# Second expert weights resident in SBUF with register-addressed matmuls, exponent rows in float32, and a reordered prologue

## The edit

- `w2` of all eight experts (2 MB) is loaded once, in two transfers, into `w2_s`. `back` addresses it with a register. The expert numbers of up to six tiles are packed as base-8 digits, times 512, into one word (`words`, four of them); TensorE reads the four words once and gets each tile's offset by a shift and a mask.
- SyncE fetches only `w1` for each tile, and waits for `h_ps` (the hidden product) of the tile four before, not for `f_ps`.
- `seg_l` and `seg_r` are float32, made of `rows`, one copy of the bank, by ScalarE (two heads), VectorE (two heads) and GpSimd (`seg_l`). The chain of bfloat16 parts is gone.
- The gates' products of all four groups run ahead of the cumulated sums; the first convolution's inputs and taps come later; the read keys go to three banks.
- `late_k` is filled by one transfer ahead of the loop, and all of `ecum` too.
- Several tiles share memory with others.

```diff
+            for k in range(2):
+                at = slice(k * E * HC * D // 2, (k + 1) * E * HC * D // 2)
+                sp.dma_start(w2_s[:, at], w2[:, at]).then_inc(load_w2, 16)
...
-            def load_experts(j):
+            def load_w1(j):
                 e = sp.value_load(te[0:1, j:j + 1], min_val=0, max_val=E - 1)
                 sp.dma_start(w1_t[:, j % 4, :], w1[bass.ds(e, 1), :, :]...).then_inc(w_loaded[j % 4], 16)
-                sp.dma_start(w2_t[:, j % 4, :], w2[:, bass.ds(e * (HC * D), HC * D)]).then_inc(w_loaded[j % 4], 16)
...
+            load_w1(2)
+            load_w1(3)
+            sp.wait_ge(ec_stored, 16)
-            def rows_of(n):
+            for n in range(3):
                 at = slice(n * GP, min((n + 1) * GP, LATE * P))
                 for half in range(2):
                     sp.dma_start(ecum[half * HD:(half + 1) * HD, :, at], ...).then_inc(ecum_in[n], 16)
+            sp.dma_start(late_k[:], bc(ec_rows...[:, LATE * P:].unsqueeze(0), [P, NH, LATE_TOKENS])).then_inc(late_in, 16)
             for j in range(4, NJ):
-                sp.wait_ge(f_ps, j - 3)
-                load_experts(j)
-                if j == 5:
-                    rows_of(2)
-                if j in ROWS_AT:
-                    late_rows(ROWS_AT.index(j))
+                sp.wait_ge(h_ps, j - 3)
+                load_w1(j)
...
# TensorE
-            pe.wait_ge(z_done, 1)
-            gates(2)
-            conv_inputs(0, 0, 6)
+            for g in range(2, NG):
+                pe.wait_ge(z_done, g - 1)
+                gates(g)
...
-            pe.wait_ge(z_done, 2)
-            gates(3)
-            conv_inputs(0, 1, 7)
+            for g in range(2):
+                read_keys(g)
...
             def hidden(j):
-                pe.wait_ge(w_loaded[j % 4], 32 * (j // 4 + 1))
+                pe.wait_ge(w_loaded[j % 4], 16 * (j // 4 + 1))
                 pe.wait_ge(xgT_done, j + 1)
+                expert[j] = pe.snap((word[j // WORD] >> 3 * (j % WORD)) & (E - 1) * HID, min_val=0, max_val=(E - 1) * HID)
...
             def back(j):
-                    ins = mm(bank[3][:, 0:D], hT[:, j % 2, h, :], w2_t[:, j % 4, h * D:(h + 1) * D],
+                    ins = mm(bank[3][:, 0:D], hT[:, j % 2, h, :], w2_s[:, bass.ds(expert[j] + h * D, D)],
                              start=(h == 0), stop=(h == HC - 1))
...
+            pe.wait_ge(words_done, 1)
+            word = [pe.value_load(words[0:1, k:k + 1], min_val=0, max_val=(E ** WORD - 1) * HID) for k in range(WORDS)]
...
+            for h in range(2):
+                pe.wait_ge(v_done, h + 1)
+                conv_inputs(0, h, 6 + h)
             log_decays(1)
...
# ScalarE
+            for h in range(2):
+                a(seg_r[:, :, h, :], rows..., ACT.Identity, scale=end_h[:, 1, h:h + 1],
+                  bias=end_h[:, 0, h:h + 1]).then_inc(seg_act, 1)
...
# GpSimd
+            g.tensor_scalar(seg_l, rows, end_s[:, 0:1], end_s[:, 1:2], ALU.mult, ALU.add).then_inc(seg_pool, 1)
...
# VectorE
+            route(v.scalar_tensor_tensor(out=at, in0=te_f[:], scalar=float(E - 1), in1=powers..., op0=ALU.min, op1=ALU.mult))
...
-            v.scalar_tensor_tensor(out=less[:], in0=part[:, 0, :], scalar=later[:, 0:1], in1=bank[2], ...)
+            route(v.tensor_reduce(word_f[:], te_w[:], AX.X, ALU.add))
...
+            v.tensor_copy(words[:], word_f[:]).then_inc(words_done, 1)
+            v.tensor_copy(rows, bank[2]).then_inc(rows_copied, 1)
...
-            v.scalar_tensor_tensor(out=part[:, 0, :], in0=part[:, 1, :], scalar=later[:, 1:2], in1=less[:], ...)
-            v.tensor_scalar(seg_l[:], part[:, 0, :], end_s[:, 0:1], end_s[:, 1:2], ALU.mult, ALU.add)
-            for h in range(NH):
+            for h in (2, 3):
                 v.tensor_scalar(seg_r[:, :, h, :], rows..., end_h[:, 1, h:h + 1], end_h[:, 0, h:h + 1], ...)
...
-            conv_taps(0, 0)
             dve.wait_ge(inv_ps, 1)
             v.tensor_copy(tok_f[:, 0:2, :]..., bank[3][:, 0:2 * NJ]).then_inc(tok_step, 1)
...
+            conv_taps(0, 0)
             conv_taps(0, 1)
```

More of the change, by code:

```diff
@@ L73 @@
 KEYS_AT = {3: 11, 6: 12, 8: 13, 9: 14, 10: 15}
-ROWS_AT = (6, 8, 10, 12, 14)
 QUAD = (0, 1, 4, 5)
+KEY_BANK = (6, 7, 2, 2)
+WORD = 6
+WORDS = (NJ + WORD - 1) // WORD
 BY_D = (14, 15)
@@ L154, in mamba_moe @@
         L = sb("L", [P, NT * NH, P])
+        seg_r = L[:, (NT - 4) * NH:, :].rearrange("p (k h) t -> p k h t", h=NH)
         r_y = sb("r_y", [P, 8 * NT * E])
@@ L162, in mamba_moe @@
         n_e = sb("n_e", [P, 8, E])
-        tiles_cmp = sb("tiles_cmp", [P, E, NT])
-        te_cmp = sb("te_cmp", [P, NJ, E])
         te_f = sb("te_f", [P, NJ])
         te = sb("te", [P, NJ], I32)
+        powers = sb("powers", [P, WORDS, WORD])
+        te_w = sb("te_w", [P, WORDS, WORD])
+        word_f = sb("word_f", [P, WORDS])
+        words = sb("words", [P, WORDS], I32)
         slot_f = sb("slot_f", [P, NT])
@@ L184, in mamba_moe @@
         x_w = sb("x_w", [P, 4, DI])
+        wT = x_w[:, 0, :].rearrange("p (h d) -> p h d", h=2)
+        w_bc = x_w[:, 1, 0:D]
         state = sb("state", [P, 2, DI])
+        decay, decay_h = (state[:, 0, k * NT * NH:(k + 1) * NT * NH] for k in range(2))
         state_d = sb("state_d", [P, DI])
         yo = sb("yo", [P, 2, 2, P])
+        tiles_cmp = yo[:, 0, 0, :].rearrange("p (e t) -> p e t", e=E)
+        te_cmp = yo[:, 1, :, :].rearrange("p h t -> p (h t)")[:, 0:NJ * E].rearrange("p (j e) -> p j e", e=E)
         xg = sb("xg", [P, 4, D])
@@ L191, in mamba_moe @@
         hT = sb("hT", [P, 2, HC, P])
+        rows, seg_l = (hT[:, k, :, :].rearrange("p c t -> p (c t)") for k in range(2))
         f_t = sb("f_t", [P, 4, D])
+        decay_8 = f_t[:].rearrange("p a d -> p (a d)").rearrange("p (k c) -> p k c", c=8)
         f_all = L[:, 0:NT, :]
@@ L218, in mamba_moe @@
         a_exp, abs_done, e_done, log_decay_done = sem("a_exp"), sem("abs_done"), sem("e_done"), sem("log_decay_done")
-        cum_ps, cum_exp, ecT_done, rows_ps, part_done, less_done, parts_done, ends_done, seg_done = (
-            sem(n) for n in ("cum_ps", "cum_exp", "ecT_done", "rows_ps", "part_done", "less_done", "parts_done", "ends_done", "seg_done"))
+        cum_ps, cum_exp, ecT_done, rows_ps, rows_copied, ends_done, seg_act, seg_dve, seg_pool = (
+            sem(n) for n in ("cum_ps", "cum_exp", "ecT_done", "rows_ps", "rows_copied", "ends_done", "seg_act", "seg_dve", "seg_pool"))
         seg_ps, L_done = sem("seg_ps"), sem("L_done")
@@ L228, in mamba_moe @@
         w_loaded = [sem(f"w_loaded{i}") for i in range(4)]
+        load_w2, powers_ready, words_done = sem("load_w2"), sem("powers_ready"), sem("words_done")
         scattered = [sem(f"scattered{i}") for i in range(4)]
@@ L279, in _ @@
             sp.dma_start(wo[:].rearrange("p c d -> p (c d)"), w_out).then_inc(load_wo, 16)
-            def load_experts(j):
+            for k in range(2):
+                at = slice(k * E * HC * D // 2, (k + 1) * E * HC * D // 2)
+                sp.dma_start(w2_s[:, at], w2[:, at]).then_inc(load_w2, 16)
+            def load_w1(j):
                 e = sp.value_load(te[0:1, j:j + 1], min_val=0, max_val=E - 1)
-                sp.dma_start(w1_t[:, j % 4, :], w1[bass.ds(e, 1), :, :].rearrange("e p n -> p (e n)"))\
-                    .then_inc(w_loaded[j % 4], 16)
-                sp.dma_start(w2_t[:, j % 4, :], w2[:, bass.ds(e * (HC * D), HC * D)]).then_inc(w_loaded[j % 4], 16)
+                sp.dma_start(w1_t[:, j % 4, :], w1[bass.ds(e, 1), :, :].rearrange("e p n -> p (e n)")).then_inc(w_loaded[j % 4], 16)
             sp.wait_ge(te_done, 1)
-            for j in range(2):
-                load_experts(j)
+            load_w1(0)
+            load_w1(1)
             sp.wait_ge(ecT_done, 1)
             sp.dma_start(ec_rows, ecT[:]).then_inc(ec_stored, 16)
+            load_w1(2)
+            load_w1(3)
+            sp.wait_ge(ec_stored, 16)
             ec_heads = ec_rows.rearrange("(q b n) t -> b q (n t)", q=2, b=2)
-            def rows_of(n):
+            for n in range(3):
                 at = slice(n * GP, min((n + 1) * GP, LATE * P))
@@ L299, in rows_of @@
                                  bc(ec_heads[half, :, at].unsqueeze(0), [HD, 2, at.stop - at.start])).then_inc(ecum_in[n], 16)
[L301 to L310, removed]
-            for j in range(4, NJ):
-                sp.wait_ge(f_ps, j - 3)
-                load_experts(j)
-                if j == 5:
-                    rows_of(2)
-                if j in ROWS_AT:
-                    late_rows(ROWS_AT.index(j))
+            sp.dma_start(late_k[:], bc(ec_rows.rearrange("(h n) t -> h (n t)", h=NH)[:, LATE * P:].unsqueeze(0),
+                                       [P, NH, LATE_TOKENS])).then_inc(late_in, 16)
+            for j in range(4, NJ):
+                sp.wait_ge(h_ps, j - 3)
+                load_w1(j)
             for k in range(4):
@@ L411, in _ @@
             pe.wait_ge(w_bc_done, 1)
```

(101 more changed lines are left out.)

30 lines of the change are left out of this document (7 added, 23 removed).

## What the kernel has to compute

```python
xn = layernorm(x)
# s: Mamba-like layer on xn
xr   = xn * rsqrt(mean(xn*xn) + 1e-6) * norm_w
z, x_ssm, B, C, dt_raw = split(xr @ in_proj_w.T)       # 256, 256, 128, 128, 4
x_conv = silu(causal_conv4(x_ssm) + conv_b)
dt = softplus(dt_raw + dt_bias);  dA = exp(-exp(A_log) * dt)
h  = h * dA_t + (dt*x_heads)_t B_t ;  y_t = h C_t       # 4 heads x 64, state 128
y  = (y + D * x_heads) * silu(z)
s  = xn + y @ out_proj_w.T
# g: top-1 mixture of experts on xn
e  = argmax(xn @ Wg + bg)                               # 8 experts
g  = silu(gelu(xn @ W1[e]) @ W2[e])                     # 128 -> 512 -> 128
out = x + s * g
```

## The kernel as it stood

| quantity | value |
|---|---|
| median of 3 runs | 161.32 us (159.16 to 165.41) |
| the profiled execution | 158.88 us, span 157.2 us |
| mean granted TensorE clock | 0.973 |
| PE, DVE, ACT, POOL busy | 85%, 69%, 52%, 44% of the span |
| DMA over the span | 22.97 MB, mean 146 GB/s |
| chain that ended last | PE 43%, DMA 26%, DVE 20%, ACT 4%, issue 4% |
| longest part of it | DMA `w_t<-w` 18% |
| `w_t<-w` | 46 transfers of 256 KB, 4.8 us each to landing |
| `late_k<-ec_rows` | 5 transfers of 256 KB, 10.9 us each to landing |

### Its profile

How to read it: one execution, slowest core, us unless ns; L and a number is a source line. 1 busy time by engine, 2 the same in 40 slices (tenths; PEclk the granted TensorE clock), 3 DMA queues, 4 the chain that set the end, 5 groups by cost and what they waited for, 6 DMA issues and landing times.

```text
span 157.2 us, 3070 instructions
## 1 busy us (share of the span) xinstructions
PE 133.1 (85%) x987; PEld 103.1 (66%) x987; DVE 108.8 (69%) x319; ACT 81.0 (52%) x198; POOL 69.3 (44%) x97
## 2 busy tenths in 40 slices
PE   6999979468959989958997998639999997999990
PEld 2459526123347888837895878529898986987870
DVE  0886895999555977474579385630887976698873
ACT  3198474878969855425362553222635845381400
POOL 7647992002760575706373535440655525162000
PEclk9999999999999999999999999975899999999997
DMA  4900005938921477495648582683446550016344
GB/s 128 320 0 2 0 0 208 306 120 202 255 59 21 149 225 229 71 320 165 242 119 269 145 233 76 131 290 122 154 120 181 187 170 32 17 38 192 80 133 133
DMA packets 18880, 22.97 MB, mean 146 GB/s; under 512 B 2064, under 2 KB 11344, under 8 KB 18864
## 3 DMA queue, kind: packets, MB, share of 16 engines
q1 hardware_dynamic: 15008, 17.66, 37.2%
q0 software_dynamic: 1744, 4.07, 9.0%
q10 hardware_dynamic: 2112, 1.05, 2.4%
HBM read 19.13 MB, written 3.64 MB: 145 GB/s over the span
## 4 chain that ended last, share of the span: by engine, by line
PE 43%; DMA 26%; DVE 20%; ACT 4%; issue 4%; SPq 2%; DVEq 0%; POOLq 0%
DMA w_t<-w 18%; PE pair_a L446 9%; PE bank L455 9%; DMA xg<-xn_rows,tok_in 5%; DMA xs<-x 3%; PE bank L503 3%; PE pair_b L486 2%; PE pair_a L389 2%; PE bank L357 2%; DVE cv L1117 2%; DVE L L1146 2%; PE bank L499 2%; PE bank L351 2%; DVE bn L896 2%; PE pair_b L542 2%
## 5 line engine op out<-in xcount | busy, mean ns | idle before, releaser
L854 POOL DMA_INDIRECT f_rows<-f_t,tok_out x23 | 23.2, 1010 | 45.8 <-ACT f_t L718 45.8
L849 POOL DMA_INDIRECT xg<-xn_rows,tok_in x23 | 23.4, 1016 | 21.2 <-DVE tok_out L1132 13.5
L446 PE MATMUL pair_a<-xgT,w_t 128*128 128x128 f32 x184 | 26.1, 287 | 5.0 <-DMA w_t<-w 4.5
L446 PEld LDWEIGHTS pair_a<-xgT,w_t 128*128 128x128 f32 x184 | 23.6, 197 | 9.6 <-DMA w_t<-w 6.8
L455 PE MATMUL bank<-w_t,hT 128*128 128x128 f32 x184 | 26.3, 287 | 0.0
L455 PEld LDWEIGHTS bank<-w_t,hT 128*128 128x128 f32 x184 | 23.3, 198 | 1.9 <-issue 1.9
L711 ACT ACTIVATE hT<-pair_a 128x512 f32<-128x512 f32 x23 | 13.7, 596 | 18.0 <-PE pair_a L446 17.9
L1117 DVE SCALAR_TENSOR_TENSOR cv<-bank,half_w,cv 128x384 f32<-128x384 f32 (+3 forms) x30 | 19.3, 643 | 4.2 <-ACT cv L667 3.4
L707 ACT ACTIVATE xgT<-pair_a 128x128 f32<-128x128 f32 x23 | 6.3, 277 | 26.2 <-PE pair_a L440 26.2
L1146 DVE TENSOR_TENSOR L<-L,pair_b 128x512 f32<-128x512 f32 x15 | 10.3, 685 | 13.7 <-PE pair_b L475 13.6
L701 ACT ACTIVATE x_w<-x_dt,sm 128x64 f32<-128x64 f32 x60 | 15.8, 342 | 0.4 <-DVE x_dt L1139 0.4
(11 more groups left out here) (212 smaller groups left out, 263.0 us busy)
## 6 DMA issues: line engine op xcount, KB each, us to landing
w_t<-w SPq DMA_DIRECT2D x46, 256.0 KB, 4.8
late_k<-ec_rows SPq DMA_DIRECT2D x5, 256.0 KB, 10.9
xn_rows<-xn POOLq DMA_DIRECT2D x1, 1024.0 KB, 7.1
ecum<-ec_rows SPq DMA_DIRECT2D x4, 256.0 KB, 5.9
out<-xn SPq DMA_DIRECT2D x4, 256.0 KB, 2.2
xs<-x SPq DMA_DIRECT2D x2, 256.0 KB, 3.8
xs<-x ACTq DMA_DIRECT2D x2, 256.0 KB, 4.3
L<-f_rows SPq DMA_DIRECT2D x2, 256.0 KB, 4.1
```

The costliest lines, as they stand in the source:

```text
L446: ins = mm(bank[j % 2][:, h * P:(h + 1) * P], w1_t[:, j % 4, h * P:(h + 1) * P], xgT[:, j % 3, :], start=True, stop=True)
L849: g.indirect_dma_start(xg[:, j % 4, :], None, xn_rows, bass.IndirectOffsetOnAxis(tok_in[:, j:j + 1], 0))\
L854: g.indirect_dma_start(f_rows, bass.IndirectOffsetOnAxis(tok_out[:, j:j + 1], 0), f_t[:, j % 4, :], None)\
```

## Forecast, written ahead of the run

The prediction took TensorE to set the pace from about 45 us on, losing time to weight and gather waits. Gains of 8.7 us less 2.8 us for registers gave 161.3 - 5.9 = 155.4 us, range 149.5 to 163.5 us.

## Measured

The edit saved 6.7% of the run time.

The kernel after takes 149.85 us (median of 4 runs, 148.07 to 150.01), the kernel before, timed beside it, 163.12 us (159.16 to 165.41). The ratio is 0.9335, 95% interval 0.9201 to 0.9468: faster. Ratios leave out slow runs and medians do not, so a ratio need not be the quotient of two medians. The profiled executions are 148.07 us after (span 146.3 us) and 158.88 us before (span 157.2 us), 10.9 us apart in span. The mean granted TensorE clock went from 0.973 to 0.994.

A forecast was written before the change was run, and what follows sets the result against it.

The forecast's parts named there:

- 23 of 46 weight transfers and the five late ones leave the loop: In the expert tiles' loop, TensorE's five waits for weights, 4.5 us, were all counted as gone.
- Gather waits: TensorE's four waits for gathered tokens, 5.8 us; about 1.5 us of them counted as gone.
- The clock: A 20 us stretch at granted clock 0.83 after idle waits, loss about 3.4 us; half, 1.7 us, counted as gained.
- Prologue: Before the loop: earlier token lists and no chain of parts, against longer float32 decay products and other work; 1 us gained.
- Registers on TensorE: Shift, mask and four addresses for each of 23 tiles, 16.6 us if all exposed; a sixth, 2.8 us, counted as lost.
- The strongest way to the slower side: Register work fully exposed between TensorE's short matmuls: 161.3 - 8.7 + 16.6 = 169 us; slower by over 2% had chance 0.20.

## Review

### Why the prediction came out as it did

The direction was right, 155.4 us was 5.5 us above the measured 149.85 us, and the range (149.5 to 163.5) held it by 0.35 us. Several terms were mis-sized, one had the wrong sign, and one cause was named too broadly. Three of the errors (gathers, clock, registers) made the forecast too slow by about 8.8 us together, and one (the prologue) too fast by 3.2 us. Net that is 5.6 us, next to the 5.5 us that the forecast was off; so close an agreement is luck, since it started from 161.3 us and the kernel before measured 163.12 us in the end.

**Main cause.** The gain comes from five transfers of 256 KB, the late chunks' rows, leaving the loop, where they stood in one queue ahead of the expert weights and took 10.9 us each. With that one part alone put into the kernel before, the loop (first to last second product of the tiles) goes from 88.2 to 75.1 us, as long as with the whole change (75.2 us), and the kernel takes 151.6 us where the one before takes 159.6 us on that chip. In the profiled executions its span is 147.8 us against 157.2 us before and 146.3 us with the whole change: 9.4 of the 10.9 us. The other 1.5 us are the start of the loop, 53.9 us with that part alone and 52.3 us with all of the change. Keeping the second weights on the chip gives nothing beside it: fetched for each tile again, with the late rows ahead, the kernel takes 149.74 us against 149.85.

**23 of 46 weight transfers and the five late ones leave the loop: 4.5 us of weight waits gone.** The size was right, the credit was not. The step took both removals together and did not ask which one counted. With late rows and second weights both back the time is 162.26 us; with the second weights alone 149.74; with the late rows alone 153.33. With either alone no product waits for a weight; only the two together make TensorE wait for weights, 6.1 us in four waits. How they do it is read from the trace of the kernel before and was not tried apart: behind a late transfer the DMA engines are half idle at 71 GB/s, and with 512 KB for each tile the weights behind it come too late.

**Gather waits: 1.5 us counted of 5.8.** All 5.8 us went, 4.0 us of them in the loop and 1.8 us at the first gather, ahead of it. A gather lands in 3.3 us at the median after, 6.6 before. GpSimd issues it, and SyncE the late rows; still, with only the late rows put back, two gathers of the chain took 9.0 and 9.1 us, and the longest with the whole change took 6.9. The Trainium skill states in "DMA: Bandwidth & Descriptors", section "Issuing engines are not separate DMA queues", that transfers from different engines run on the same 16 DMA engines and interleave. The trace agrees, by these gathers.

**The clock: half of 3.4 us counted.** All of it went. The loop after has a granted clock of 1.00 from end to end, and a stretch at 0.83 returns in the kernel that has both back. Before, it fell to 0.50 between 104 and 105 us, after a wait of 2.1 us for a gather and within one of 1.7 us for a weight, and came back at 111 us; so with those waits gone there was no reason to keep half.

**Prologue: 1 us gained.** It failed. The first second product of a tile starts at 52.3 us and not at 50.1: 2.2 us lost. The token lists do come earlier, and the first gather is issued at 35.3 and not at 38.2 us. But behind that the prologue got longer at two places. One is the decay matrices. In the trace of before, one stage of decay products, from its first product to the exponential that reads it:

```profile
34.88 0.39 PE L431 MATMUL pair_a<-seg_r,seg_l 32*128 32x512 bf16 x2
...
35.85 1.02 ACT L691 ACTIVATE L<-pair_a 128x1024 f32<-128x1024 f32 x1 [1.36 <-PE pair_a L433]
```

and in that of after:

```profile
35.24 0.70 PE L426 MATMUL pair_a<-L,hT 32*128 32x512 f32 x2
...
36.95 1.02 ACT L691 ACTIVATE L<-pair_a 128x1024 f32<-128x1024 f32 x1 [0.83 <-PE pair_a L428]
```

0.97 us became 1.71 in float32. From the first stage's exponential to the fourth's it is 10.1 us before and 12.5 us after: 1.3 us more in the first step, where 1.96 us of the first convolution's products now stand, then 0.7 and 0.3 us. A step of VectorE's convolution waits for a result of ScalarE that stands behind the first exponential of the fourth stage.

The other is VectorE's order. In before, and then in after:

```profile
42.40 1.92 DVE L1117 SCALAR_TENSOR_TENSOR cv<-bank,half_w,cv 128x384 f32<-128x384 f32 x3
...
45.47 0.46 PE L440 MATMUL pair_a<-ident,xg 128*128 128x128 f32 x2 [1.79 <-DMA xg<-xn_rows,tok_in]
...
46.18 0.42 DVE L1139 TENSOR_TENSOR x_dt<-bank,sm 128x256 f32<-128x256 f32 x1 [1.87 <-PE bank L467]
```

```profile
45.49 0.41 PE L435 MATMUL pair_a<-ident,xg 128*128 128x128 f32 x2
46.78 0.41 PE L466 MATMUL bank<-ident,cv 128*128 128x128 f32 x2 [0.88 <-DVE cv L1211]
...
46.55 1.92 DVE L1121 SCALAR_TENSOR_TENSOR cv<-bank,half_w,cv 128x384 f32<-128x384 f32 x3
...
48.38 0.41 DVE L1142 TENSOR_TENSOR x_dt<-bank,sm 128x256 f32<-128x256 f32 x1
```

The first gathered tokens are transposed at the same time in both, at 45.5 us; before, TensorE had waited 1.8 us for them. All of the 2.2 us is lost behind this point: 1.0 us until the convolution's result is there, which is the decay matrices' delay, and 1.2 us because VectorE makes `x_dt` behind 1.92 us of convolution taps that in before it had done while the gather was on its way. This split is read from the two traces; it was not tried with a kernel. The earlier gathers still pay: with the late rows ahead in the old prologue, TensorE waits 4.0 us for the first gathers and the loop begins at 53.9 us.

**Registers on TensorE: 2.8 us, a sixth of 16.6.** They cost about nothing. The kernel with constant addresses takes 149.65 us against 149.85, and its loop is 75.0 us long against 75.2. The work is in the trace: 92 operations of 46 ns and 42 of 36 ns on TensorE's queue, 92 x 0.046 + 42 x 0.036 = 5.7 us. As taking it out changes nothing, it most likely runs while products already queued keep the array busy. The strongest way to the slower side, 169 us, rested on this being exposed, and falls with it; its price for an address, SyncE's 0.18 us between two issues, was four times too high besides.

**The sum by the traces.** In the loop TensorE no longer waits 4.5 us for weights and 4.0 us for gathers, and it is idle for 8.7 us less. It is busy for 4.3 us less with the same products, of which the clock's 3.4 us are the larger part and the rest stays open. Together that is the loop's 13.0 us. Less 2.2 us of prologue it is 10.8 us, and the spans differ by 10.9 us. The medians differ by 13.3 us, since the profiled execution of before, 158.88 us, was its fastest and lies 4.2 us under its median, and that of after 1.8 us under its own.

### What to carry to other kernels

When two streams share a queue, look first at the one that moves few bytes per microsecond, and not at the one that moves the most: taking 1.25 MB of slow transfers out of the loop gave all that there was to gain in it, and 6 MB of second weights added nothing. The costs did not add, though: with both put back the kernel took 162.26 us, and taking out the second weights alone brought it to 153.33, the late rows alone to 149.74. What a part is worth depends on which others are there. Look for transfers whose time to landing is far above that of others of their size, and ask what stands behind them. A transfer moved ahead of a loop must still not meet the loop's first loads: the same move cost 3.8 us at the loop's start where the late rows and the first gathers were both issued 3 us later. And address arithmetic on TensorE's registers, 5.7 us of it, cost nothing that could be measured here, where products are queued ahead of it.

### What the runs showed of the hardware

- Transfers of 256 KB in rows of 512 bytes, all partitions reading the same few rows, took 10.9 us at the median, and weights of the same size 3.3 us beside no such transfer. The Trainium skill, "DMA: Bandwidth & Descriptors", section "Specifications", puts the smallest transfer for line rate at 512 bytes or more. These rows stand at that limit, and this case's traces show 71 GB/s at a DMA share of 0.48 while one such transfer is on its way, and 230 GB/s at 0.88 with five of them issued one right behind another. The measurement decides: 512 bytes was not enough for this pattern. What of it is the rows' length is open; 1280 KB in rows of 2560 bytes, also read by all partitions, took 10.6 us.
- Busy shares of the DMA engines did not tell who would be late: TensorE waited for nothing at a share of 0.69 and 191 GB/s, and stood still behind a stretch at 0.48.
- The clock fell after idle stretches of a few us at the loop's start too. With five late transfers moved ahead of the loop of the kernel before, TensorE was busy for 0.79 of 4 us, and the next 4 us ran at 0.50, the lower of its two levels, 1.2 GHz; with one transfer in that place it was busy for 1.75 of 4 us and got 0.73 after.
- The same four products of the first gates took 1.88 us in the profiled execution of the kernel after and 3.37 us in that of the kernel with constant addresses, ahead of anything in which the two differ. The executions of the kernel after lie at 148.07 us (clock 0.994) and at 149.8 to 150.1 us (0.981 to 0.988). The products account for 1.5 us of that distance; that the start's clock makes all of it is likely, as only the first of these executions has a trace.
